# Third projection bank in PSUM, and the skip term D*x taken from TensorE to ScalarE and VectorE

### What does this kernel compute?

```python
proj = layernorm(x) @ W_in.T                 # z (512), xBC (640), dt (4)
xc = silu(causal_conv4(xBC) + conv_b)        # x_ssm: 4 heads x 128, B and C: 64 each
dt = softplus(dt_raw + dt_bias)
y = ssd(x_ssm, dt, -exp(A_log), B, C) + x_ssm * D[:, None]      # the skip term
y = y * rsqrt(mean(y * y) + eps) * silu(z)
x = x + y @ W_out.T
h = layernorm(x)
ids, w = grouped_topk(sigmoid(h @ gate_w), bias)                # 64 experts, 6 chosen
x = x + routed_experts(h, ids, w) + (silu(h @ ws_gate) * (h @ ws_up)) @ ws_down
```

### Which lines change?

The projection slots go round three banks; the third is the former bTR, and what went through bTR now goes through bXT, with waits on both sides. The diagonal matrix is gone, and with it one of the two or three matmuls per head and tile into bY. In its place ScalarE writes D*x of each head of a sequence into the tile `g` (`skip`), VectorE adds bY to it in place (`add_skip`), ScalarE squares the sum from SBUF, and VectorE multiplies it by silu(z) in place (`tile_out`), at places in its order further back. bY is free once the sum is made. On TensorE two more iterations are written out ahead of the loop.

```diff
@@ -67,7 +67,8 @@
 SLOTS = [("ssq", "C"), ("sel", "D"), ("out0", "C"), ("out1", "C"), ("m8", "A"), ("dt", "A"),
          ("m4", "A"), ("router", "C"), ("m5", "A"), ("m6", "A"), ("gate", "C"), ("up", "C"), ("m7", "A"),
          ("m0", "A"), ("m1", "A"), ("down0", "C"), ("down1", "C"), ("m2", "A"), ("m3", "A")]
-BANK = {name: n % 2 for n, (name, _) in enumerate(SLOTS)}
+BANK = {name: (n + 1) % 3 for n, (name, _) in enumerate(SLOTS[:-1])}
+BANK[SLOTS[-1][0]] = 2
...
@@ -121,7 +122,7 @@
         abc = sb("abc", [P, H])
         dtb = sb("dtb", [P, H])
         dsk = sb("dsk", [P, H])
-        dskip_diag = sb("dskip_diag", [P, H, P])
+        ahead = sb("ahead", [P, PER_LOT * P])
         bias_b = sb("bias_b", [P, E])
         ident = sb("ident", [P, P])
         tri = sb("tri", [P, P])
...
@@ -269,14 +269,13 @@
             n = lot % 2 * 9 + (0, LOT, 2 * LOT - 1)[c] + b - c
             return same_homes[n // 8][:, n % 8]
 
-        bTR = bank("bTR")
-        bR = [bank("bR0"), bank("bR1")]
+        bR = [bank("bR0"), bank("bR1"), bank("bR2")]
         bXT = bank("bXT")
         bSEG = bank("bSEG")
         bSM = bank("bSM")
         bCS = bank("bCS")
         bY = bank("bY")
-        bGU = [bSEG, bTR]
+        bGU = [bSEG, bR[2]]
 
         sems = {}
 
...
@@ -384,8 +383,7 @@
                           for c in range(2)]
                 order = [n for n, _ in SLOTS]
                 last = sorted((x[-1] for x in stages if x), key=order.index)
-                if before[1] != "maybe" or last[-1] in A_SLOTS:
-                    last = last[-1:]
+                last = last[-1:]
             for n in last:
                 wait_read(pe, n, it - behind[n])
 
...
@@ -501,7 +499,7 @@
         def _(pe):
             mm, tr = nc.tensor.matmul, nc.tensor.transpose
 
-            def front(s, par, j):
+            def front(s, par, j, turned=None):
                 b = j % 2
                 tile = slice(j * P, (j + 1) * P)
 
@@ -517,6 +515,8 @@
                     pe.wait_ge(xd_ready, at(s, TILES, j - 1))
                     pe.wait_ge(ex_ready, at(s, TILES, j - 1))
                     pe.wait_ge(bd_ready, at(s, TILES - 1, j - 1))
+                    if turned:
+                        pe.wait_ge(*turned)
                 for h in range(H):
                     last = tr(bXT[:, h * HD:(h + 1) * HD], xc[:, par, h, tile], ident[:])
                 last.then_inc(xt_ready, 1)
...
@@ -561,17 +561,15 @@
                                   xd[:, b, h], start=True, stop=True)
                     last.then_inc(ds_ready, 1)
                 if j > 0:
-                    pe.wait_ge(g_ready, at(s, TILES, j - 1))
+                    pe.wait_ge(sum_ready, at(s, TILES, j - 1))
                 elif not isinstance(s, int) or s > 0:
-                    pe.wait_ge(g_ready, at(s - 1, TILES, TILES - 1))
-                tile = slice(j * P, (j + 1) * P)
+                    pe.wait_ge(sum_ready, at(s - 1, TILES, TILES - 1))
                 pe.wait_ge(w_ready, at(s, TILES, j))
                 if j > 0:
                     pe.wait_ge(cst_copied, at(s, TILES - 1, j - 1))
                 for h in range(H):
                     a, hl = divmod(h, 2)
-                    mm(bY[:, h * P:(h + 1) * P], dskip_diag[:, h], xc[:, par, h, tile], start=True, stop=False)
-                    last = mm(bY[:, h * P:(h + 1) * P], xd[:, b, h], Wt[:, b, h], start=False, stop=(j == 0))
+                    last = mm(bY[:, h * P:(h + 1) * P], xd[:, b, h], Wt[:, b, h], start=True, stop=(j == 0))
                     if j > 0:
                         last = mm(bY[:, h * P:(h + 1) * P], S[:, b, a], csT[:, b, h], start=False, stop=True)
                 last.then_inc(y_ready, 1)
...
@@ -585,17 +583,18 @@
                 else:
                     pe.wait_ge(trA_copied, at(s, KD, k - 1))
                 for j in range(TILES):
-                    last = tr(bTR[:, j * P:(j + 1) * P], xn[:, j, k * P:(k + 1) * P], ident[:])
+                    last = tr(bXT[:, j * P:(j + 1) * P], xn[:, j, k * P:(k + 1) * P], ident[:])
                 last.then_inc(trA_ready, 1)
 
             def turn_mid(s, k, prev):
                 if k == 0:
                     pe.wait_ge(x2_ready, at(s, 1))
-                    pe.wait_ge(*prev)
+                    for read in prev:
+                        pe.wait_ge(*read)
                 else:
                     pe.wait_ge(trC_copied, 1 + at(s, KD, k - 1))
                 for j in range(TILES):
-                    last = tr(bTR[:, j * P:(j + 1) * P], xr[:, j, k:D:KD], ident[:])
+                    last = tr(bXT[:, j * P:(j + 1) * P], xr[:, j, k:D:KD], ident[:])
                 last.then_inc(trC_ready, 1)
 
             def project(s, name):
...
@@ -695,14 +691,19 @@
                                     prev.append((trA_copied, at(it, KD, KD - 1)))
                                 if not isinstance(it, int):
                                     prev.append((trC_copied, 1 + at(it - 2, KD, KD - 1)))
+                                if hasB:
+                                    prev.append((xd_ready, at(it, TILES, 0)))
                                 turn_in(it + 1, 0, prev)
                         elif name == "LN1b":
                             if hasA:
                                 turn_in(it + 1, 1, [])
                         elif name == "LN2a":
                             if hasC:
-                                turn_mid(it - 1, 0, (trA_copied, at(it + 1, KD, KD - 1)) if hasA else
-                                         (trC_copied, 1 + at(it - 2, KD, KD - 1)))
+                                prev = [(trA_copied, at(it + 1, KD, KD - 1)) if hasA else
+                                        (trC_copied, 1 + at(it - 2, KD, KD - 1))]
+                                if hasB:
+                                    prev.append((xd_ready, at(it, TILES, 1)))
+                                turn_mid(it - 1, 0, prev)
                         elif name == "LN2b":
                             if hasC:
                                 turn_mid(it - 1, 1, None)
...
@@ -732,7 +733,7 @@
                     back(it, par, 0)
                 fill("LN1b")
                 if hasB:
-                    front(it, par, 1)
+                    front(it, par, 1, (trA_copied, at(it + 1, KD, KD - 1)) if hasA else None)
                 fill("m8", "dt")
                 if hasB:
                     turn_c(it, 1)
@@ -741,7 +742,7 @@
                     back(it, par, 1)
                 fill("LN2b")
                 if hasB:
-                    front(it, par, 2)
+                    front(it, par, 2, (trC_copied, 1 + at(it - 1, KD, KD - 1)) if hasC else None)
                 fill("router", "m5")
                 if hasB:
                     turn_c(it, 2)
...
@@ -757,11 +758,19 @@
                     back(it, par, 3)
                 fill("m1", "down0", "down1", "m2", "m3")
 
-            schedule(pe, iteration)
+            iteration(-1, 1, True, False, False, None)
+            iteration(0, 0, True, True, False, (True, False))
+            iteration(1, 1, True, True, True, (True, False))
+            iteration(2, 0, True, True, True, (True, True))
+            with pe.Fori(1, (NSEQ - 2) // 2) as pair:
+                iteration(2 * pair + 1, 1, True, True, True, None)
+                iteration(2 * pair + 2, 0, True, True, True, None)
+            iteration(NSEQ - 1, 1, False, True, True, (True, True))
+            iteration(NSEQ, 0, False, False, True, (False, True))
 
 
             pe.wait_ge(ktok_ready, 1)
-            tr(bTR[0:CAP, 0:E], ktok[E:P], ident[E:P, E:P]).then_inc(tokt_ready, 1)
...
@@ -900,11 +911,11 @@
 
             def copy_in(s, k):
                 act.wait_ge(trA_ready, at(s, KD, k))
-                fn(xnT[:, k], bTR[:], ACT.Copy).then_inc(trA_copied, 1)
+                fn(xnT[:, k], bXT[:], ACT.Copy).then_inc(trA_copied, 1)
 
             def copy_mid(s, k):
                 act.wait_ge(trC_ready, at(s, KD, k))
-                fn(x2T[:, k], bTR[:], ACT.Copy).then_inc(trC_copied, 1)
+                fn(x2T[:, k], bXT[:], ACT.Copy).then_inc(trC_copied, 1)
 
             def tap(s, n):
 
@@ -1005,13 +1016,23 @@
                               scale=dth[:, par, j * H + h:j * H + h + 1])
                 last.then_inc(xd_ready, 1)
 
-            def square(s, j):
-                act.wait_ge(y_ready, at(s, TILES, j))
+            def skip(s, par, h):
+
+                act.wait_ge(xc_ready, at(s, 5, h + 1))
+                if h == 0:
+                    if not some(s) and s == 0:
+                        act.wait_ge(abc_ready, 2)
+                    if some(s) or s >= 2:
+                        act.wait_ge(projC_ready, 1 + at(s - 2, len(C_SLOTS), C_SLOTS.index("out1")))
+                fn(g[:, par, h], xc[:, par, h], ACT.Copy, scale=dsk[:, h:h + 1]).then_inc(skip_ready, 1)
+
+            def square(s, par, j):
+                act.wait_ge(sum_ready, at(s, TILES, j))
                 if j >= 2:
```

(79 more changed lines are left out.)

### What does the profiler show before the change?

How to read it: one execution, slowest core, us unless ns; L and a number is a source line. 1 busy time by engine, 2 the same in 40 slices (tenths; PEclk the granted TensorE clock), 3 DMA queues, 4 the chain that set the end, 5 groups by cost and what they waited for, 6 DMA issues and landing times. The chain is left out here.

```text
span 719.2 us, 11224 instructions
## 1 busy us (share of the span) xinstructions
PE 599.6 (83%) x3121; PEld 403.2 (56%) x3121; DVE 469.9 (65%) x1500; ACT 328.2 (46%) x874; POOL 264.6 (37%) x279
## 2 busy tenths in 40 slices
PE   3767999789898978898899789898978653999994
PEld 1325657546664646475557546664656532777772
DVE  1652637777567777765777767568768887555550
ACT  3355565454555444545545464565244000454551
POOL 4132444232433332423333233433332301457754
PEclk9997899799899989998999899999989865999998
DMA  9100200102010301021003101100540531699732
GB/s 295 37 0 1 67 0 2 37 0 68 30 37 0 98 1 36 0 95 37 0 2 97 36 0 47 49 7 0 171 119 1 152 87 48 182 259 283 186 61 26
DMA packets 37371, 47.76 MB, mean 66 GB/s; under 512 B 5460, under 2 KB 32448, under 8 KB 37184
## 3 DMA queue, kind: packets, MB, share of 16 engines
q1 hardware_dynamic: 32320, 40.17, 18.3%
q0 software_dynamic: 4992, 6.97, 5.0%
HBM read 34.63 MB, written 12.88 MB: 66 GB/s over the span
## 5 line engine op out<-in xcount | busy, mean ns | idle before, releaser
L617 PE MATMUL bR<-front 128*128 128x512 f32 x288 | 156.0, 679 | 40.7 <-DVE acc L1423 29.8
L617 PEld LDWEIGHTS bR<-front 128*128 128x128 f32 x288 | 56.7, 212 | 100.5 <-issue 48.6
L1229 POOL TENSOR_TENSOR xc<-cth,acc 128x512 f32<-128x512 f32 x40 | 50.7, 1267 | 148.8 <-ACT cth L925 148.8
L1420 DVE SCALAR_TENSOR_TENSOR acc<-bR,cw,acc 128x511 f32<-128x511 f32 x80 | 59.8, 748 | 43.6 <-ACT acc L917 40.7
L1236 POOL TENSOR_TENSOR sq<-sq 128x256 f32<-128x256 f32 x32 | 23.3, 728 | 127.6 <-ACT sq L1014 127.6
L573 PE MATMUL bY<-xc,dskip_diag 128*128 128x128 f32 x256 | 54.7, 297 | 0.9 <-ACT csT L990 0.9
L574 PE MATMUL bY<-Wt,xd 128*128 128x128 f32 x256 | 51.4, 284 | 0.0
L623 PE MATMUL bR<-wout,g 128*128 128x256 f32 x224 | 50.0, 381 | 1.4 <-DVE ms L1477 1.4
L1315 POOL DMA_INDIRECT g<-rows,idxT x32 | 31.8, 993 | 45.0 <-issue 40.9
L573 PEld LDWEIGHTS bY<-xc,dskip_diag 128*128 128x128 f32 x256 | 41.6, 202 | 9.6 <-issue 9.6
L1014 ACT ACTIVATE sq<-bY 128x512 f32<-128x512 f32 x32 | 19.0, 593 | 60.8 <-PE bY L576 51.3
(11 more groups left out here) (268 smaller groups left out, 1341.9 us busy)
## 6 DMA issues: line engine op xcount, KB each, us to landing
rows<-xr SPq DMA_DIRECT2D x8, 640.0 KB, 3.3
front<-in_x SPq DMA_DIRECT2D x8, 512.0 KB, 3.5
xres<-in_x SPq DMA_DIRECT2D x8, 512.0 KB, 6.3
out_y<-yo SPq DMA_DIRECT2D x8, 512.0 KB, 5.0
wgu<-in_w_gate SPq DMA_DIRECT2D x12, 192.0 KB, 4.3
wgu<-in_w_up SPq DMA_DIRECT2D x12, 192.0 KB, 4.9
wdr<-in_w_down SPq DMA_DIRECT2D x12, 192.0 KB, 5.6
front<-in_w_gate SPq DMA_DIRECT2D x10, 192.0 KB, 4.5
```

Source lines behind the costliest of these rows:

```text
L617: last = mm(dst[:], win[:, k, m * P:(m + 1) * P], xnT[:, k, :], start=(k == 0), stop=(k == KD - 1))
L1229: tt(xc[:, par, c], cth[:, n % 2], acc[:, n % 2], ALU.mult).then_inc(xc_ready, 1)
L1420: stt(a[:, k:L], src[:, 0:L - k], cw[:, c, 3 - k:4 - k], a[:, k:L], ALU.mult, ALU.add).then_inc(conv_step, 1)
```

### What were the times without the change?

| what | before |
|---|---|
| median of three runs | 717.18 us |
| the profiled execution's own time | 720.96 us |
| its span in the trace | 719.2 us |
| TensorE matmuls, busy | 599.6 us (83%) |
| VectorE, busy | 469.9 us (65%) |
| ScalarE, busy | 328.2 us (46%) |
| between 200 and 270 us: TensorE, VectorE, ScalarE busy | 61.2, 51.4, 35.3 of 70 us |
| one iteration of the loop, from first x transpose to first x transpose | 309.38 to 375.25 us |
| 250 to 420 us: TensorE waiting until a projection bank was read, by all readers | 10.3 + 3.4 + 1.9 + 1.6 + 1.1 = 18.3 us |
| mean granted clock of TensorE | 0.924 of full speed |

### Faster or slower?

The edit cost 3.1% of the run time.

The changed kernel takes 740.84 us (median of four runs, 738.99 to 742.08) against 719.14 us before (four runs): a ratio of 1.031, interval 1.025 to 1.036. It is 21.7 us slower, where 27 us faster was forecast. The profiled execution took 742.08 us, its span is 740.3 us.

A forecast was written before the change was run, and what follows sets the result against it. The prediction took TensorE's in-order queue to bound the loop. It summed 28 (matmuls removed) + 25 (third bank) - 14 (bXT waits) - 12 (VectorE additions) = 27 us faster, 717 - 27 = 690 us, range 674 to 706.

The forecast's parts named there:

- TensorE's queue sets the pace, so 28 us of removed matmuls count whole: Loop: TensorE's in-order queue bounds it; 16 skip-term matmuls per sequence, 3.5 us, over 8 sequences save 28 us.
- a quarter to a third of the matmuls into bY: Matmuls into bY on TensorE: the share claimed for the removed skip term.
- The third bank, less the waits for copies out of bXT, gives 11 us: Projection banks: 25 us gained from fewer waits for a bank's readers, less 14 us of TensorE waits for bXT copies.
- 14 were expected: bXT: transposes wait about 1 us for ScalarE's copy, twice per iteration; 14 us over seven iterations.
- the 25 that were counted as gain: Projection-bank waits: a third bank gives readers about 1.9 us more; half taken back, 3.5 us in each of seven iterations.
- Four additions per sequence on VectorE cost 12 us: VectorE: four additions from PSUM take 2.8 us per sequence; 1.5 us of that counts as later bank reads, 12 us.
- 0.6 us were expected: ScalarE: it has room for its four scalings, at about 0.6 us each.
- The way to the other side: Loop: VectorE becomes the bound, additions delay the convolution, bXT waits exceed a copy; about 725 us; slower by over 1%: 0.05.
- nearly 54 us: VectorE's work in one shortened iteration, in order, by which it would become the bound.

### Why was the prediction wrong?

**The main cause.** In the changed kernel ScalarE can square a tile of y only when VectorE has added the skip term to it. Before, it squared bY as soon as TensorE was done. VectorE goes through its work in a fixed order and comes to the addition late; behind the square wait ScalarE's decays and tanhs, GpSimd's sums, its root for the second norm and its weighing, and in the end TensorE. With the square reading another tile of the same size, so that it no longer waited for the addition, and all else as changed, the kernel took 720.9 us instead of 740.8: this one wait costs 19.9 us. TensorE's own waits fell by 16.9 us with it, 10.0 of them in the wait for silu(z), whose tanh had stood behind ScalarE's square. The prediction saw the additions as time on VectorE and not as a new link in front of ScalarE and GpSimd.

**TensorE's queue sets the pace, so 28 us of removed matmuls count whole: wrong.** With the diagonal matmuls left out and nothing put in their place the kernel took 715.2 us against 718.1: 3 us. TensorE was busy 83% of the span and idle a tenth of the loop, but its short waits were mostly for VectorE (15.5 of 21.2 us between 250 and 420 us), and a shorter queue only reached them sooner. With the matmuls out its waits rose by 19.8 us in sum, the one for the convolution's last read from 29.8 to 39.2 us, and its mean granted clock fell from 0.924 to 0.909. The Trainium skill, "Perfetto Trace Analysis", section "Identifying the Most-Contended Engine", says that matmul busy share is no good measure of how close TensorE is to its roofline, that its headroom is judged by MFU (the share of the peak rate of matmul work) or by the busy share of its weight loads, and that the most contended engine is the one with the highest occupancy. The trace agrees: weight loads 56%, VectorE 65%, and by this VectorE was the more contended one. The prediction also called the skip term a quarter to a third of the matmuls into bY; it is a half in the first tile and a third in the others. The 28 us do not rest on that.

**The third bank, less the waits for copies out of bXT, gives 11 us: near in the sum, off in the terms.** With three banks and the diagonal matmuls kept, the kernel took 708.7 us against 718.1, 9.4 us less. The copies cost TensorE 5.5 + 5.1 us of waits there, where 14 were expected. The waits for a bank's readers fell from 48.8 to 12.6 us, more than the 25 that were counted as gain, but waits for ScalarE's decays (9.2 to 19.8 us), for the turned C behind them (1.2 to 8.6) and for VectorE's norm (7.5 to 19.7) took their place. These last were not in the prediction, so that 9.4 came near 11 is in part luck.

**Four additions per sequence on VectorE cost 12 us: the size is not refuted, but no run timed them alone.** From the kernel with three banks alone (708.7 us) to the one with the skip term moved and the squares early (720.9 us) it is 12.2 us. This holds the additions, ScalarE's scalings (711 ns each, where 0.6 us were expected) and the gates' new place, less whatever the missing diagonal matmuls give back. VectorE's busy time rose by 21.3 us in all.

**The sum.** From 718.1 us the banks take 9.4, the moved skip term without the late squares adds 12.2, and the late squares add 19.9: 740.8 us. These are the differences along one order of steps, and they depend on it: with two banks the moved skip term costs 25.3 us, and the third bank then takes only 2.6 off. The two parts alone, 25.3 and -9.4, would make 15.9; together they cost 22.7. The forecast of 690 us took 28 us for matmuls that were worth 3, and had nothing for the squares.

**The way to the other side** was named as VectorE's becoming the bound, with its additions stalling on y and delaying the convolution, and gave 725 us. VectorE was indeed the engine, but the additions hardly stalled on y (3.4 us in all). They came late by VectorE's own order, and others waited for them. Nor were the waits for copies out of bXT much longer than a copy: 0.7 to 0.8 us against 0.60. The "nearly 54 us" of VectorE in an iteration mixed lengths: 51.4 us in 70 are 48.4 in 65.9, and with the additions 51.2.

### What carries over to other kernels?

Before work is moved off the busiest engine, leave it out in a trial: if the time hardly moves, that engine only waits in other places, and work given to the engines that release its waits can cost more than it frees. Where an operand gets a new producer, follow all its readers through the in-order queues behind them: a short operation put between a producer and a reader delays everything that the reader's engine, and the next one's, have in line. A third bank and a moved computation in one change should be timed apart; here one gained 9.4 us and the other lost 25, and together they lost 22.7, not 15.9.

### What was not expected of the hardware?

The gate now multiplies two tiles from SBUF where one came from PSUM. It takes 769 ns in the mean against 692, and GpSimd's product datri of tri and dA went from 1039 to 1138 ns. The medians did not move, 692 and 1039 ns: a few became much longer, up to 1247 and 1490 ns, where the longest before took 693 and 1045. One gate took 1.25 us, beside a GpSimd sum that started 0.02 us earlier (timeline):

```profile
542.86 0.72 POOL L1257 TENSOR_TENSOR sq<-sq 128x256 f32<-128x256 f32 x1 [12.47 <-ACT sq L1035]
542.88 1.25 DVE L1494 TENSOR_TENSOR g<-g,sz 128x512 f32<-128x512 f32 x1 [0.57 <-ACT sq L1035]
```

The Trainium skill, "SBUF — State Buffer", section "Summary: rules for kernel authors", says that an operation of VectorE with two SBUF inputs and one of GpSimd that reads SBUF block each other, the later waiting for the earlier. These rows agree with it roughly: the sum had 0.70 us left when the gate started, which with 0.69 of its own makes an estimate of 1.39 us, and it took 1.25. In the changed kernel the two effects are small, 2.5 us and 3.2 us of busy time. With ScalarE's squares further back in its order, where the gates waited 6.4 us instead of 1.0 for the square that GpSimd's sum waits for too, the median gate took 1026 ns.

The granted clock of TensorE was also lower behind waits. It waited 0.87 us for cs before 267.00, and the clock was at the lower level, 1.2 GHz, from there to 270; it waited 2.07 us for xr before 272.73 and 0.58 us before 274.06, and the clock was low again from 274 to 280. The eight entries into bCS took 1.12 us at 274.06, where they took 0.66 us at 330.50, at the upper level. Stretches of the changed kernel (length, busy of TensorE, its weight loads, VectorE, ScalarE and GpSimd, granted clock, share and GB/s of DMA):

```profile
275.00:278.00 3.00, 3.00 (x15) 2.89 (x14) 2.67 (x10) 1.50 (x3) 1.26 (x1) 0.50 0.05 11
...
281.00:285.00 4.00, 4.00 (x25) 2.82 (x24) 3.58 (x7) 2.42 (x8) 1.51 (x3) 1.00 0.00 2
```

Over the loop the mean clock was 0.95 before, 0.93 after, and 0.97 with three banks alone. So it is likely that a part of what a wait costs comes behind it; no run here shows how much.
